# A graph layer on one core: edge lists loaded as one strip per partition, and the payload of a unit stored edge by edge

## The chip, the core and the metric

The kernel runs on one core of one Trainium2 chip. Its engines work side by side and wait for each other by semaphores: TensorE (PE in the profile, its weight loads PEld), VectorE (DVE), ScalarE (ACT), GpSimd (POOL) and SyncE (SP), which only issues DMAs. The metric is the device time in microseconds (us). The kernel before takes 2320.46 us, the median of three runs (2316.43 to 2326.18).

## The reference, cut to what matters

```python
N, E, D, H = 12500, 200000, 128, 512      # nodes, edges (sorted by dst), width, hidden width
h = maximum(layernorm(x), 0)
agg = segment_sum(h[src], dst, N) / maximum(degree, 1)
h = relu(agg @ Wg + h @ Ws + bg)          # 128 -> 128
h = tanh(h @ W1 + b1)                     # 128 -> 512
h = tanh(h @ W2 + b2)                     # 512 -> 512
out = x + (h @ W3 + b3)                   # 512 -> 128
```

## The kernel before, in words

**Table.** A table `h_table` with the normalised rows, each as a high and a low float16 half, is written to device memory in seven chunks: DVE takes the statistics (`norm_stats`, lines 1261 and 1265), ACT and DVE scale, SP stores (line 497). POOL waits for the whole table before it gathers from it.

**Edge lists.** The two lists `src` and `dst` (200,000 int32 each) are wanted with 128 consecutive edges down the partitions, so that column t of `idx_all` and `dst_all` is edge tile t (1563 tiles). ACT loads each list into `stage` as 13 blocks of 128 rows of 128 edges: one DMA for the first 12 blocks (line 1029), one for the 101 whole rows of the last block (line 1032), one for the last 64 edges (line 1034). DVE fills the last block with padding beforehand (lines 1244, 1245). ACT casts to float32 (`cast_stage`, line 1070), PE transposes block by block (line 655), and DVE (`take_idx`, line 1301) and ACT (`take_dst`, line 1076) copy the turned blocks out of PSUM.

**Blocks.** The 12,500 nodes are 49 blocks of 256. The first 32 are summed by gathered rows: POOL issues one indirect DMA per edge tile (line 613), 16 to a step, into a ring of 64 tiles; PE multiplies one-hot matrices (DVE, line 1394) with 19 ring tiles per step (line 704, `sum_tiles`). There are 64 steps. The step s, when its sums are done, lets DVE hand out the indices of step s+3 (`fill_idx`, line 1465), and POOL starts the next 16 gathers. The last 17 blocks are "units", which need no gather: the edges of a unit are ranked and sorted by the group of their source row, and PE multiplies one-hot matrices with the table kept in SBUF.

**A unit.** Its up to 36 columns of edges (UT = 36) and 49 groups (HI = 49) are worked in four parts. `place_edges` writes `hits`, 49 x 36 per partition (line 1486). `load_edges` multiplies `hits` with two payloads (the source's code and the node) into `oh_pay` (line 1502, twice per unit). `scan_places`, `rank_edges` and `spread_ranks` (lines 1515, 1521, 1524, 1532) give each edge its rank as a one-hot matrix. `place_chunk` on PE (line 753) then multiplies, for each of the 36 columns t, the one-hot of the ranks with the 98 payload values (2 payloads x 49 groups) of that column; the 36 matmuls of a unit come in four chunks of 9. ACT takes the result (`take_q`), PE turns it (line 761), and it goes through device memory to all partitions (`spread_codes`). Then `gather_pairs` (lines 780 and 1147) and `sum_unit` (line 795) follow.

**Order.** The order is written out by hand in 17 periods (`PERIOD_STEPS`, `period(n)` on each engine). A period works one unit, 4 or 2 steps and 3 or 2 blocks of dense layers. In a period with 4 steps PE runs chunks 0 and 1 of the next unit after the third step, then layer 3 of a block beside the fourth step, layer 4, and chunks 2 and 3; in a period with 2 steps all four chunks stand around one layer 4. After them come `turn_out` (line 853, waits for ACT's line 1133), `turn_codes` and `sum_unit`. On DVE `load_edges` stands in the first third of a period: after the first step, before the scan, some `match_nodes` (line 1564) and the `residual` (line 1613), which waits for PE's `turn_out`.

**Layout of the payload.** `oh_pay` is laid out payload, group, column. DVE writes it in order; PE reads, for one column t, 98 values that lie 36 values (72 bytes) apart.

## Time and profile before

| | |
|---|---|
| median of three runs | 2320.46 us (2316.43 to 2326.18) |
| the profiled execution, its own time | 2316.57 us |
| its span, first to last instruction | 2314.1 us |
| granted TensorE clock, mean | 0.814 |
| PE busy | 1492.4 us, 64%, 8357 instructions |
| PE weight loads busy | 1115.4 us, 48% |
| DVE busy | 1074.0 us, 46%, 2596 instructions |
| ACT busy | 561.0 us, 24% |
| POOL busy | 989.8 us, 43% |
| DMA | 132.16 MB, mean 57 GB/s |

The table is read with care. Matmuls are pipelined, and a matmul's own duration overlaps the next one's; the distance of two starts is what a matmul costs in a dense row. No engine is busy all the time, so the end is set by a chain that changes engines, and what an edit is worth depends on where it stands in that chain. Idle time before an instruction is put down to a releaser: "issue" means that the profile shows nothing it waited for, and "remote" that the releaser is not known to it. On one core "another core or an unknown queue" in the chain has the same meaning.

### The profile page before, as it was taken

Reading aid. Unit: us, or ns where it says so; the run is one execution under the profiler, and the core shown is the slowest. Engines: PE = TensorE matmul, PEld = TensorE weight load, DVE = VectorE, ACT = ScalarE, POOL = GpSimd, SP = SyncE. Lnnn points to the kernel's source line nnn. Section 1 sums busy time; section 2 is a strip of 40 time slices with the busy share of each in tenths; the row PEclk is TensorE's granted clock in tenths of the full one; section 3 lists DMA queues with packets and bytes.
Section 4 is the critical chain, followed back from the end, with each engine's and each line's share of the span. In section 5 each row is a group of like instructions: output and inputs, shape, how many; then the busy total and the mean of one; then the engine's idle time right before and its main releaser. Section 6 shows DMA issues by size and latency. Waiting matters only on the chain.

```text
span 2314.1 us, 25107 instructions
## 1 busy us (share of the span) xinstructions
PE 1492.4 (64%) x8357; PEld 1115.4 (48%) x8357; DVE 1074.0 (46%) x2596; ACT 561.0 (24%) x1167; POOL 989.8 (43%) x1043
## 2 busy tenths in 40 slices
PE   0021766576767677667776766686766776786678
PEld 0011654354545455455554544454545554564456
DVE  2461845353455454355454625345535552555231
ACT  1350313031213131123131303131313130322132
POOL 7346154635252635352533363534363245225430
PEclk9955977687778888788887878778878786888799
DMA  6231021111121121211122121122121212111210
GB/s 217 76 100 46 17 73 43 53 50 52 58 62 42 46 62 48 64 42 56 50 62 70 32 76 33 48 60 69 33 69 42 63 39 81 27 56 52 69 39 8
DMA packets 86475, 132.16 MB, mean 57 GB/s; under 512 B 23892, under 2 KB 65496, under 8 KB 82648
## 3 DMA queue, kind: packets, MB, share of 16 engines
q0 software_dynamic: 33024, 67.70, 11.0%
q1 hardware_dynamic: 49110, 61.26, 8.2%
q10 hardware_dynamic: 4226, 1.63, 0.3%
q8 instruction: 76, 1.25, 0.2%
q14 instruction: 39, 0.32, 0.0%
HBM read 117.50 MB, written 13.01 MB: 56 GB/s over the span
## 4 chain that ended last, share of the span: by engine, by line
PE 50%; another core or an unknown queue 24%; issue 14%; DVE 8%; ACT 4%; DMA 0%; DVEq 0%; SPq 0%; ACTq 0%
PE banks L829 13%; PE banks L795 11%; PE banks L780 7%; PE banks L814 6%; PE banks L704 5%; PE banks L753 3%; PE banks L841 2%; DVE arena L1261 1%; DVE onehot L1394 1%; PE banks L853 1%; DVE arena L1553 1%; ACT arena L1147 1%; ACT dense L1126 1%; PE banks L732 1%
## 5 line engine op out<-in xcount | busy, mean ns | idle before, releaser
L613 POOL DMA_INDIRECT ring<-h_table,idx_slot x968 | 927.6, 958 | 1239.0 <-DVE idx_slot L1465 890.3
L829 PE MATMUL banks<-dense,w 128*128 128x256 f32 (+1 forms) x1568 | 422.6, 391 | 28.7 <-ACT dense L1126 28.2
L829 PEld LDWEIGHTS banks<-dense,w 128*128 128x128 f32 x1568 | 273.8, 197 | 69.3 <-ACT dense L1126 28.9
L795 PE MATMUL banks<-arena 128*128 128x257 f16 x1666 | 255.8, 316 | 78.5 <-issue 78.0
L1147 ACT CAST arena<-banks 128x512 f16<-128x512 f32 (+1 forms) x425 | 237.9, 579 | 275.2 <-PE banks L780 136.7
L780 PE MATMUL banks<-xin,arena 128*128 128x256 f16 (+1 forms) x1666 | 240.3, 276 | 64.4 <-DVE arena L1553 50.5
L795 PEld LDWEIGHTS banks<-arena 128*128 128x128 f16 x1666 | 183.6, 112 | 147.3 <-issue 103.9
L1564 DVE TENSOR_SCALAR arena<-node,qd 128x256 f16<-128x256 f16 x833 | 173.2, 292 | 171.1 <-remote 84.5
L704 PE MATMUL banks<-ring,onehot 128*128 x1121 | 233.7, 295 | 10.0 <-issue 8.9
L780 PEld LDWEIGHTS banks<-xin,arena 128*128 128x128 f16 (+1 forms) x1666 | 157.6, 98 | 115.6 <-DVE mean_rows L1591 43.4
L841 PE MATMUL banks<-dense,w 128*128 128x256 f32 x392 | 134.5, 469 | 94.7 <-ACT dense L1126 70.8
L1126 ACT ACTIVATE dense<-banks,b2c 128x256 f32<-128x256 f32 (+1 forms) x196 | 93.1, 477 | 383.8 <-remote 204.6
L1613 DVE TENSOR_TENSOR dense<-banks,xblk 128x256 f32<-128x256 f32 x49 | 20.8, 424 | 346.1 <-issue 267.3
L1465 DVE COPY idx_slot<-idx_all 128x16 int32<-128x16 int32 x57 | 9.9, 174 | 341.9 <-PE banks L704 190.4
L814 PE MATMUL banks<-dense,w 128*128 128x256 f32 (+1 forms) x392 | 161.2, 540 | 5.4 <-issue 3.6
L1394 DVE TENSOR_TENSOR onehot<-iota,banks 128x2432 f16<-128x2432 f16 (+1 forms) x61 | 161.9, 2655 | 2.1
L704 PEld LDWEIGHTS banks<-ring,onehot 128*128 128x128 f16 x1121 | 118.6, 106 | 91.5 <-issue 36.1
L853 PE MATMUL banks<-ident,outT 128*128 128x128 f32 x98 | 29.3, 396 | 205.1 <-ACT outT L1133 142.3
L753 PE MATMUL banks<-arena 128*128 128x98 f16 x612 | 120.2, 367 | 51.1 <-issue 46.4
L841 PEld LDWEIGHTS banks<-dense,w 128*128 128x128 f32 x392 | 83.3, 240 | 125.9 <-ACT dense L1126 76.0
L1553 DVE TENSOR_SCALAR arena<-arena,code_ptr 128x768 f16<-128x768 f16 (+1 forms) x272 | 105.9, 449 | 43.8 <-PE banks L780 43.1
L753 PEld LDWEIGHTS banks<-arena 128*128 128x128 f16 x612 | 73.7, 122 | 95.0 <-issue 52.5
(140 smaller groups left out, 1357.3 us busy)
## 6 DMA issues: line engine op xcount, KB each, us to landing
arena<-unit_codes SPq DMA_DIRECT2D x17, 1568.0 KB
ring<-h_table,idx_slot POOLq DMA_INDIRECT x968
xin<-in_x_dram SPq DMA_DIRECT2D x6, 1024.0 KB, 6.1
h_table<-xin SPq DMA_DIRECT2D x6, 1024.0 KB, 3.8
tblk<-h_table SPq DMA_DIRECT2D x48, 128.0 KB
xblk<-in_x_dram SPq DMA_DIRECT2D x48, 128.0 KB
out_dram<-dense SPq DMA_DIRECT2D x48, 128.0 KB
arena<-in_x_dram,arena POOLq DMA_INDIRECT x64
```

Of the source, the lines that this page charges most:

```text
L613: nc.gpsimd.indirect_dma_start(out=ring_tiles[:, k * GT + j, 0:2 * D], out_offset=None, in_=table, in_offset=bass.IndirectOffsetOnAxis(ap= ...
L704: mm = nc.tensor.matmul(main_ps[:, 0:2 * D + 1], onehot[:, s % 2, j, :], ring_column(window_slot(s, lead, j)), start=(j == 0), stop=(j == ...
L753: mm = nc.tensor.matmul(q_ps, oh_rank[:, c % 2, t], oh_pay[:, :, :, c * CT + t].rearrange("p k g -> p (k g)"), start=(c == 0 and t == 0), ...
L780: mm = nc.tensor.matmul(to, wide_l[0:rows, piece % WSLOTS, k, j, :], tab[0:rows, 2 * g + j, :], start=(j == 0), stop=(j == 1))
L795: mm = nc.tensor.matmul(unit_ps[h][:, 0:2 * D + 1], wide[:, (NP + p) % WSLOTS, g - lo, h * P:(h + 1) * P], unit_msgs[:, g, 0:2 * D + 1], s ...
L814: mm = nc.tensor.matmul(l2_ps[c][:, 0:w], w1[:, c * P:(c + 1) * P], h1T[:, 0:w], start=True, stop=True)
L829: mm = nc.tensor.matmul(l3_ps[c][:, 0:w], w2[:, q, c * P:(c + 1) * P], h2T[:, q, 0:w], start=(q == 0), stop=(q == HC - 1))
L841: mm = nc.tensor.matmul(outT_ps, w3[:, q], h3T[:, q], start=(q == 0), stop=(q == HC - 1))
L1147: nc.scalar.copy(unit_msgs[:, 2 * pr:2 * pr + wide_of, 0:2 * D], unit_ps[pr % 2][:, 0:wide_of * 2 * D].rearrange("p (g d) -> p g d", d=2 * ...
L1394: nc.vector.tensor_tensor(onehot[:, b, 0:n], iota16[:].unsqueeze(1).to_broadcast([P, n, P]), held.unsqueeze(2).to_broadcast([P, n, P]), AL ...
L1553: ins = nc.vector.tensor_scalar(wide_l[:, p % WSLOTS, 0:hi - lo, j, :], codes[:, lo * P:hi * P].rearrange("p (g w) -> p g w", w=P), code_p ...
L1564: ins = nc.vector.tensor_scalar(wide[:, (NP + p) % WSLOTS, g - lo], node16[:], qd[:, g:g + 1], None, ALU.is_equal)
```

## The change: what it does

Two things change, and both leave every value that is computed as it was.

**Strips.** A list is loaded as one strip of 13 x 128 = 1664 consecutive edges per partition: one DMA for 120 whole strips, one for the last 320 edges. Both now wait for the padding, which DVE writes over partitions 96 to 127 and all 1664 columns, before them. A block of the stage is now every 13th edge tile, so the copies after the transposes write their 128 columns 13 elements (52 bytes) apart.

**Payload.** `oh_pay` is laid out column, payload, group. PE reads 98 adjacent values for one column. DVE writes with a step of 98 values (196 bytes) from one column to the next.

```diff
-    FULLQ = (E // P) - (IC - 1) * P
-    ODD = E % P
+    STRIP = IC * P
+    FULLQ = E // STRIP
+    ODD = E % STRIP
+    PAD_FROM = FULLQ // 32 * 32
...
+        stage_rows = ring[:, 0:2 * STAGED].bitcast(I32).rearrange("p (k e) -> p k e", k=2)
+        idx_by_chunk = idx_all[:].rearrange("p (q c) -> p c q", c=IC)
+        dst_by_chunk = dst_all[:].rearrange("p (q c) -> p c q", c=IC)
...
-        oh_pay = arena[:, A_PAY:A_OHR].rearrange("p (k g t) -> p k g t", k=2, t=UT)
+        oh_pay = arena[:, A_PAY:A_OHR].rearrange("p (t k g) -> p t k g", k=2, g=HI)
...
-                                          oh_pay[:, :, :, c * CT + t].rearrange("p k g -> p (k g)"),
+                                          oh_pay[:, c * CT + t].rearrange("p k g -> p (k g)"),
...
-                act.dma_start(stage[:, k, 0:IC - 1, :],
-                              a[0:(IC - 1) * P * P].rearrange("(c q e) -> q c e", q=P, e=P)).then_inc(s, 16)
                 act.wait_ge(stage_padded, k + 1)
-                act.dma_start(stage[0:FULLQ, k, IC - 1, :],
-                              a[(IC - 1) * P * P:E - ODD].rearrange("(q e) -> q e", e=P)).then_inc(s, 16)
-                act.dma_start(stage[FULLQ:FULLQ + 1, k, IC - 1, 0:ODD],
-                              a[E - ODD:E].rearrange("(q e) -> q e", q=1)).then_inc(s, 16)
+                act.dma_start(stage_rows[0:FULLQ, k], a[0:E - ODD].rearrange("(q e) -> q e", e=STRIP)).then_inc(s, 16)
+                act.dma_start(stage_rows[FULLQ:FULLQ + 1, k, 0:ODD], a[E - ODD:E].rearrange("(q e) -> q e", q=1)
+                              ).then_inc(s, 16)
...
-                    act.wait_ge(s, 48)
+                    act.wait_ge(s, 32)
...
-                    nc.scalar.copy(dst_all[:, 4 * q * P:(4 * q + n) * P], turn_ps[TB + q][:, 0:n * P]
-                                   ).then_inc(dst_turned, 1)
+                    nc.scalar.copy(dst_by_chunk[:, 4 * q:4 * q + n],
+                                   turn_ps[TB + q][:, 0:n * P].rearrange("p (c q) -> p c q", c=n)).then_inc(dst_turned, 1)
...
-            nc.vector.memset(stage[:, 0, IC - 1, :], 0).then_inc(stage_padded, 1)
-            nc.vector.memset(stage[:, 1, IC - 1, :], OFF).then_inc(stage_padded, 1)
+            nc.vector.memset(stage_rows[PAD_FROM:P, 0], 0).then_inc(stage_padded, 1)
+            nc.vector.memset(stage_rows[PAD_FROM:P, 1], OFF).then_inc(stage_padded, 1)
...
-                    nc.vector.tensor_copy(idx_all[:, lo:hi], turn_ps[q][:, 0:hi - lo]).then_inc(idx_turned, 1)
+                    nc.vector.tensor_copy(idx_by_chunk[:, 4 * q:4 * q + n],
+                                          turn_ps[q][:, 0:n * P].rearrange("p (c q) -> p c q", c=n)).then_inc(idx_turned, 1)
...
-                    ins = nc.vector.tensor_tensor(oh_pay[:, k], hits[:, :, 1:GW],
+                    ins = nc.vector.tensor_tensor(oh_pay[:, :, k].rearrange("p t g -> p g t"), hits[:, :, 1:GW],
                                                   place_ps[:, 1 + k].unsqueeze(1).to_broadcast([P, HI, UT]), ALU.mult)
```

## Rows read from the trace of the kernel before

**Rows 1.** The page's chain that ended last, by engine and line.
```profile
PE 50%; another core or an unknown queue 24%; issue 14%; DVE 8%; ACT 4%; DMA 0%; DVEq 0%; SPq 0%; ACTq 0%
PE banks L829 13%; PE banks L795 11%; PE banks L780 7%; PE banks L814 6%; PE banks L704 5%; PE banks L753 3%; PE banks L841 2%; DVE arena L1261 1%; DVE onehot L1394 1%; PE banks L853 1%; DVE arena L1553 1%; ACT arena L1147 1%; ACT dense L1126 1%; PE banks L732 1%
```

**Rows 2.** Groups by line: count, busy us, mean ns of one, idle before and releasers.
```profile
L753 PE MATMUL banks<-arena 128*128 128x98 f16 x612 | 120.2, 367 | 51.1 <-issue 46.4 <-DVE arena L1532 4.7
```

**Rows 3.** Timeline of PE: start us, us, instructions of one line run together.
```profile
1052.40 0.39 PE L721 MATMUL banks<-ident,tblk 128*128 128x128 f16 x4
1052.62 0.39 PE L732 MATMUL banks<-ident,mean_rows 128*128 128x128 f32 x2
...
1178.82 0.63 PE L721 MATMUL banks<-ident,tblk 128*128 128x128 f16 x4
1179.25 0.64 PE L732 MATMUL banks<-ident,mean_rows 128*128 128x128 f32 x2
...
1374.23 3.54 PE L753 MATMUL banks<-arena 128*128 128x98 f16 x18
```

**Rows 4.** Busy time in stretches; the third number from the end: PE's granted clock.
```profile
1374.20:1377.20 3.00, 3.00 (x17) 2.06 (x16) 2.76 (x2) 0.47 (x1) 2.35 (x3) 0.50 0.19 49
1052.40:1053.00 0.60, 0.60 (x10) 0.58 (x8) 0.00 (x0) 0.00 (x0) 0.00 (x0) 1.00 0.00 0
1178.80:1179.40 0.60, 0.60 (x7) 0.58 (x5) 0.50 (x3) 0.00 (x0) 0.00 (x0) 0.50 0.00 0
```

**Rows 5.** Timeline, a period with 4 steps; in brackets idle before and releaser.
```profile
1126.72 3.55 PE L753 MATMUL banks<-arena 128*128 128x98 f16 x18
1128.91 0.17 DVE L1465 COPY idx_slot<-idx_all 128x16 int32<-128x16 int32 x1
1148.61 0.94 POOL L613 DMA_INDIRECT ring<-h_table,idx_slot  x1 [0.30 <-issue]
1149.58 2.93 PE L841 MATMUL banks<-dense,w 128*128 128x256 f32 x6 [10.29 <-issue]
1153.71 3.52 PE L753 MATMUL banks<-arena 128*128 128x98 f16 x18
1153.91 0.47 ACT L1133 ACTIVATE outT<-banks,b3c 128x256 f32<-128x256 f32 x1 [0.79 <-PE banks L841]
```

**Rows 6.** Timeline of a period with 2 steps: PE, POOL and ACT.
```profile
1036.43 3.54 PE L753 MATMUL banks<-arena 128*128 128x98 f16 x18
1036.95 0.95 POOL L613 DMA_INDIRECT ring<-h_table,idx_slot  x1 [0.30 <-issue]
1040.34 0.47 ACT L1133 ACTIVATE outT<-banks,b3c 128x256 f32<-128x256 f32 x1 [16.17 <-remote]
```

**Rows 7.** Groups of DVE by line and shape, over the whole run.
```profile
L1502 DVE TENSOR_TENSOR arena<-arena,banks 128x1764 f16<-128x1764 f16 x34 | 67.2, 2019 | 0.0
L1524 DVE TENSOR_REDUCE banks<-arena 128x36 f32<-128x1764 f16 x17 | 59.8, 3521 | 0.6
L1509 DVE CAST arena<-banks 128x49 f16<-128x49 f32 x17 | 6.1, 360 | 0.0
L1580 DVE COPY counts<-banks 128x1 f32<-128x1 f32 x34 | 5.2, 153 | 73.8 <-PE banks L795 73.8
```

**Rows 8.** Timeline of DVE: the residual behind a unit's payload and scan.
```profile
1099.81 0.42 DVE L1613 TENSOR_TENSOR dense<-banks,xblk 128x256 f32<-128x256 f32 x1 [9.65 <-issue]
```

**Rows 9.** Timeline of the start: ACT's queue, DVE and POOL.
```profile
2.03 11.78 ACTq L1032 DMA_DIRECT2D ring<-in_src_dram  x1
28.74 0.25 DVE L1274 RECIPROCAL arena<-arena 128x16 f32<-128x16 f32 x1 [17.00 <-issue]
40.87 0.18 DVE L1265 BATCH_NORM_AGGREGATE arena<-arena 128x2 f32<-128x6 f32 x1 [1.21 <-issue]
120.90 2.08 DVE L1301 CAST idx_all<-banks 128x512 int32<-128x512 f32 x4
143.05 0.94 POOL L613 DMA_INDIRECT ring<-h_table,idx_slot  x1 [59.45 <-DMA h_table<-xin]
```

More of the change, by code:

```diff
@@ L1297, in take_idx @@
                 for q in range(TB):
-                    lo = 4 * q * P
-                    hi = min(lo + 4 * P, IC * P)
+                    n = min(4, IC - 4 * q)
                     dve.wait_ge(turned, q + 1)
-                    nc.vector.tensor_copy(idx_all[:, lo:hi], turn_ps[q][:, 0:hi - lo]).then_inc(idx_turned, 1)
+                    nc.vector.tensor_copy(idx_by_chunk[:, 4 * q:4 * q + n],
+                                          turn_ps[q][:, 0:n * P].rearrange("p (c q) -> p c q", c=n)).then_inc(idx_turned, 1)
                 dve.wait_ge(idx_turned, TB)
```

## The prediction

> **What bounds the kernel now.** I read the chain of waits first. PE holds 50% of it, an unknown releaser 24%, "issue" 14%, DVE 8% [rows 1]. The reader is to see that no single line rules: the dense layer L829 has 13%, the matmuls that place a unit's edges, L753, have 3%, about 69 us of 2314. Then the groups by line: L753 has 612 matmuls and 120.2 us of busy time [rows 2]. So by the chain some 51 us of L753 lie beside something that ends later.
>
> Then PE's timeline, for what one matmul costs in a dense row. Eighteen of L753 take 3.54 us from the first start to the last end; less the last one's own length (3.54 - 0.37 = 3.17 us for 17 distances) a matmul costs 187 ns [rows 2, 3]. That stretch ran at half clock (0.50, which is 1.2 GHz) [rows 4]; at full clock eighteen take 3.55 us, the same [rows 5]. So these matmuls do not follow PE's clock. A matmul with 128 adjacent float16 columns does: four of L721 are (1052.62 - 1052.40)/4 = 55 ns apart at full clock and (1179.25 - 1178.82)/4 = 107 ns at half clock [rows 3, 4]. L753 has fewer columns, 98, and differs in that they are read 72 bytes apart. I take the step as the cause.
>
> Last, what stands around L753, by the timelines of two periods. In a period with 4 steps DVE hands out indices at 1128.91, POOL issues 16 gathers until 1148.61 + 0.94 = 1149.55, and PE, after chunks 0 and 1 and layer 3, stands idle for 10.29 us until 1149.58 [rows 5]. In a period with 2 steps ACT's L1133 sits idle 16.17 us, with an unknown releaser, and starts at 1040.34, 2.4 us after POOL's run of gathers ended (1036.95 + 0.95 = 37.90); PE's placing matmuls ended at 1036.43 + 3.54 = 1039.97, inside that wait [rows 6]. I read this as: while POOL issues a run of gathers, hand-overs between the other engines come late and are caught up when the run ends. The start of a run is set by the end of a step, and the placing matmuls in front of a run's end can't move that end.
>
> **The change part by part.** The sum is made against the profiled execution's own time, 2316.6 us (3.9 us under the median of 2320.5).
>
> *Reads in order by PE.* With 98 adjacent values a matmul should cost what L721 costs, 55 ns at full clock and 107 ns at half [rows 3, 4]: the weight load of 128 columns is the same, and the columns are fewer. The saving is 187 - 55 = 132 ns or 187 - 107 = 80 ns; for a mean clock near that of the whole run I take 108 ns. The upper bound is 612 x 108 = 66 us; the lower is 0, if the distance isn't due to the step. How much counts:
> - Chunks 2 and 3 of the ten periods with 4 steps (1153.71 to 1157.23): ACT's output is ready at 1153.91 + 0.47 = 1154.38, so PE is what everybody waits for, and the saving is on the path [rows 5]. 10 x 18 x 108 ns = 19.4 us.
> - Chunks 0 and 1 there: the wait of 10.29 us behind them covers them [rows 5]. Of 10 x 1.94 = 19 us I count 6, since an earlier layer 3 passes one more hand-over before they become late.
> - All four chunks in the six periods with 2 steps: covered by the wait that ends at 1040.34 [rows 6]. 0 of 6 x 36 x 108 ns = 23 us.
> - The first unit, placed at the start, where DVE paces the chunks: 2 us of 3.9.
>
> Together -27 us. What is late next is POOL's run, which starts where it did.
>
> *Writes with a step by DVE.* 34 instructions of 1764 elements, 2.02 us each today, 67.2 us in all [rows 7]. No row has such a write of this size. From below: no slower, 2.02 us. From above: L1509 writes 49 float16 values 74 bytes apart and takes 360 ns, where one value takes 153 (L1580); (360 - 153)/48 = 4.3 ns per element, so 0.15 + 1764 x 4.3 ns = 7.7 us [rows 7]. Between them L1524, which reads the same 1764 float16 values with a step of 74 bytes, takes 3.52 us, 2.0 ns per element [rows 7]. I take that one, being nearest in size, layout and step: +1.5 us each, +3.0 us per unit. Behind it on DVE stand the scan, the node matches and the residual, which is idle for 9.65 us before it starts; the seventeen periods have 9.3 to 10.0 us there, of which one row stands for all [rows 8]. So sixteen units cost nothing, and if the cover were gone 16 x 3.0 = 48 us. The first unit is placed in a stretch where DVE is never idle: +3 us.
>
> The Trainium skill, page "Vector Engine (DVE) Microarchitecture Reference", section "Measured stream behaviour on trn2", gives 1.71 to 2.51 ns per element for a destination that hops at every element, against 1.05 in order; by it one L1502 would be an estimated 3.1 to 4.5 us, +2.2 to +5 us per unit, which the same idle time covers. It speaks against the change, but less than L1509 does. No trace of before shows the operation itself.
>
> *Strips.* ACT issues six list DMAs today. The one for 101 rows takes 11.78 us, the one of dst a like time, and DVE, which needs ACT's root for the first table chunk, is idle 17.00 us until 28.74 [rows 9]. With four DMAs, two of them of 120 long rows, the issue may be as quick as 0.2 to 0.7 us each or as slow as today's 11.78; I take quick. The gain is at most those 17.00 us. But DVE then runs one instruction every 1.4 us (0.18 busy after 1.21 idle) while POOL issues its first 64 gathers [rows 9], and the 17 us won are partly spent at that pace: 17/1.4 = 12 short instructions, worth about 3 us at full pace. Between 3 and 17 I take 5. It is on the path, for POOL waits for the table until 143.05, idle 59.45 us [rows 9]. The load itself now waits for the padding, two memsets of 1664 columns in place of 128, some 3 us by DVE's other rates; DVE has nothing else to do then, and the lists are wanted only after the second table chunk: 0.
>
> The turned blocks are copied with a step of 52 bytes. DVE's four copies take 2.08 us [rows 9]; at 2.0 ns per element 1664 x 2.0 + 0.6 = 3.9, +1.8 us, at 4.3 ns +5.7, at no penalty 0. I take 1.8 on DVE and 1 on ACT, whose copies stand beside it; both engines are full there.
>
> *Sum.* -27 + 3 - 5 + 1.8 + 1 = -26 us: 2290 us.
>
> **The rivals.**
> - *All of L753 is on the path.* The chain's 3% speaks for more than I count: 69 us of 120 on the chain, times 108/187, is 40 us. If the late hand-overs move with PE's work, all 66 us count and the start gives its 17: 2317 - 66 - 17 + 6 = 2240. Against it are the waits behind chunks 0 and 1 [rows 5, 6].
> - *Everything is covered.* If the run of gathers that begins at the fourth step hides chunks 2 and 3 too (it begins about when they do), what is left is the start and what shifts there: -27 becomes -5, and the sum 2312. For it: the same waits [rows 6]; against: PE runs densely from 1153.71 on.
> - *The stepped write decides: slower.* At 4.3 ns per element L1502 takes 7.7 us, 11.4 us more per unit, above the 9.65 us of idle time [rows 7, 8]. The point is 2.02 + 9.65/2 = 6.8 us for one L1502; beyond it DVE is late for the residual and, behind it, for the next indices, so for POOL's run. At 7.7 it is 16 x 1.8 = 29 us, the first unit 11, the copies 8: 2317 + 48 - 27 - 5 = 2333. Against it: L1509 is so short that its 360 ns may be a fixed cost, and L1524 has the same step without it.
> - *The step isn't what costs.* L753 stays at 187 ns, and only the DVE costs and the start remain: 2317 + 3 + 3 - 5 = 2318.
>
> **How the numbers follow.** A measurement here tells 0.5%, 11.6 us, from no change. Chances: the forecast 0.47, all on the path 0.20, everything covered 0.19, the stepped write 0.09, the step isn't the cause 0.05. The likeliest has its own range of 2272 to 2304, from the 3 to 17 us of the start, 0 to 19 us for chunks 0 and 1, and the half clock. The range over the cases runs from 2245, near all on the path, to 2318, and leaves out the slower case and the lowest edge. Faster by over 0.5% (under 2309): the first two whole and a quarter of "covered" (0.05), 0.72. Within 0.5%: the rest of "covered" and the case without effect, 0.19. Slower: 0.09.
>
> **What would show it.** The distance of L753's matmuls (eighteen in 1.0 to 2.0 us instead of 3.5) at either clock; L1502's mean near 3.5 us, below 6.8; the idle time before L1613 shorter by what L1502 grew, not gone; the idle time before L841 in periods with 4 steps longer by up to 2 us; DVE's idle time of 17.00 us at the start gone, and POOL's first table gather before 143. Wrong it would be if L753 kept its 187 ns, if DVE became busy without a gap up to L1613, or if PE's idle time grew by all that L753 gave back.

## The result, and the profile after

The change makes the kernel slower. After it takes 2343.22 us (median of 10 runs, 2335.63 to 2350.27), before 2317.51 us on the same chip (10 runs, 2313.65 to 2326.18): ratio of the two 1.0105, 95% interval 1.0088 to 1.0121 (the bare medians give 1.0111). The profiled execution of after took 2345.64 us, its span 2343.3 us, at a mean clock of 0.800.

The page of after, engines and the chain that ended last:

```profile
PE 1404.0 (60%) x8357; PEld 1070.4 (46%) x8357; DVE 1292.0 (55%) x2596; ACT 564.6 (24%) x1167; POOL 989.2 (42%) x1043
...
PE 43%; another core or an unknown queue 31%; issue 11%; DVE 9%; ACT 4%; DMA 1%; DVEq 0%; SPq 0%; ACTq 0%
```

PE is 88 us less busy than the 1492.4 us of before and DVE 218 us more, yet DVE's part of the chain grew by one point only. The part that grew is the unknown releaser, from 24% to 31% [rows 1]: some 170 us that no engine's work accounts for. That is the line to follow.

The groups by line and shape of after (busy us, mean ns of one, idle time before and its releasers):

```profile
L1504 DVE TENSOR_TENSOR arena<-arena,banks 128x1764 f16<-128x1764 f16 x34 | 285.6, 8610 | 0.0
L758 PE MATMUL banks<-arena 128*128 128x98 f16 x612 | 46.5, 240 | 58.3 <-issue 48.0 <-DVE arena L1534 10.2
L1135 ACT ACTIVATE outT<-banks,b3c 128x256 f32<-128x256 f32 x49 | 23.2, 473 | 299.9 <-remote 263.1 <-issue 25.0 <-PE banks L846 11.9
L1157 ACT COPY q_sb<-banks 128x98 f32<-128x98 f32 x17 | 4.1, 239 | 110.8 <-remote 104.5 <-PE banks L758 6.3
```

The placing matmuls (L753 before, L758 after) fell from 120.2 to 46.5 us busy [rows 2]. The stepped write (L1502, now L1504) went from 2.02 to 8.61 us [rows 7]. And ACT's copy of the placed payloads (L1155, now L1157), 17 times in the program, stands idle for 110.8 us, where L1155 had 44.1 in before.

**Where the time is lost.** The spans of the two profiled executions differ by 29.2 us (the medians by 25.7). I cut both traces at the start of DVE's instruction that writes `hits`, once per unit, and take the distances; "the next hits" below means this instruction for the next unit:

| stretch | before | after | |
|---|---|---|---|
| start, to the first unit's hits | 283.7 | 279.1 | -4.6 |
| first unit | 70.3 | 78.3 | +8.0 |
| five periods with 4 steps (hits at 708, 841, 1278, 1410 and 1848 us of before) | 661.7 | 690.4 | +28.7 |
| four other periods with 4 steps | 522.5 | 525.1 | +2.6 |
| six periods with 2 steps | 528.2 | 526.0 | -2.2 |
| last unit to the end, the last two periods | 247.7 | 244.5 | -3.2 |
| sum | 2314.1 | 2343.3 | +29.2 |

The table says that the loss is no general slowness: it is a mean of 5.7 us in each of five periods (3.6 to 7.9), and 8 us once.

**One of the five, before.** Timelines of POOL, DVE, ACT and PE of the kernel before (start, length, line, count, idle time before and its releaser):

```profile
779.39 0.94 POOL L613 DMA_INDIRECT ring<-h_table,idx_slot  x1 [7.22 <-DVE idx_slot L1465]
...
790.37 0.39 PE L704 MATMUL banks<-ring,onehot 128*128 x2
...
798.95 0.94 POOL L613 DMA_INDIRECT ring<-h_table,idx_slot  x1 [0.30 <-issue]
...
802.83 0.17 DVE L1465 COPY idx_slot<-idx_all 128x16 int32<-128x16 int32 x1 [17.25 <-remote]
803.81 0.94 POOL L613 DMA_INDIRECT ring<-h_table,idx_slot  x1 [3.92 <-DVE idx_slot L1465]
807.91 0.24 ACT L1155 COPY q_sb<-banks 128x98 f32<-128x98 f32 x1 [2.86 <-issue]
```

POOL issues the third run of 16 gathers from 779.39 on. PE ends the fourth step's sums at 790.37 + 0.39 = 790.76, 11.4 us into the run, but DVE learns of it only at 802.83, after the run ended (799.89). The fourth run starts at 803.81, and ACT's copy at 807.91, early in it, waits 2.86 us.

**The same one, after:**

```profile
783.85 0.94 POOL L618 DMA_INDIRECT ring<-h_table,idx_slot  x1 [9.65 <-DVE idx_slot L1467]
...
792.35 0.39 PE L709 MATMUL banks<-ring,onehot 128*128 x2
...
795.55 0.97 PE L758 MATMUL banks<-arena 128*128 128x98 f16 x18
...
795.90 0.22 DVE L1467 COPY idx_slot<-idx_all 128x16 int32<-128x16 int32 x1 [5.86 <-remote]
...
809.29 0.47 ACT L1135 ACTIVATE outT<-banks,b3c 128x256 f32<-128x256 f32 x1 [14.33 <-remote]
809.82 0.69 PE L858 MATMUL banks<-ident,outT 128*128 128x128 f32 x2 [13.29 <-issue]
...
823.37 0.94 POOL L618 DMA_INDIRECT ring<-h_table,idx_slot  x1 [0.30 <-issue]
...
829.65 0.24 ACT L1157 COPY q_sb<-banks 128x98 f32<-128x98 f32 x1 [19.89 <-remote]
829.75 0.42 DVE L1615 TENSOR_TENSOR dense<-banks,xblk 128x256 f32<-128x256 f32 x1 [29.17 <-remote]
829.95 0.47 PE L766 MATMUL banks<-ident,q_sb 128*128 128x128 f32 x1 [19.45 <-ACT q_sb L1157]
```

The sums now end 792.74 - 783.85 = 8.9 us into the run, and this hand-over gets through: DVE hands the indices out at 795.90, while POOL is still issuing. So POOL goes on without a stop. Its third and fourth run are one run of 32 gathers, 783.85 to 824.31. PE has placed everything by 796.5, but ACT's `outT` waits 14.33 us and its copy 19.89 us more, until 829.65, 5.3 us after the run's end. Before, the copy came 807.91 - 802.83 = 5.1 us after the fourth step's hand-out; now it comes 33.8 us after. In the five periods the next hits come 25.7 to 26.0 us after the last gather of the fourth run; in before 16.0 to 17.2 us. The joined runs end 1 to 5 us earlier, counted from the period's start, and what stands behind the placed payloads ends 9 us later, counted from the run's end: 4 to 8 us lost per period. Counted from the third run's start, the next hits come after 66.2 to 66.5 us in place of 60.2 to 61.3; that is 26.7 of the 28.7 us. `outT` itself comes here at 809.29, 4.6 us after the first of the second sixteen gathers (804.65), so it doesn't wait for the end of the joined run; the copy and the residual do.

### The profile page after: what moved, and what is told of

Same layout as the page of the kernel before. It is cut to its first block, busy times and chain, and to the rows that moved or that the text cites. A ratio compares the mean times of both kernels' runs of the same rounds, so it can differ in the third digit from the quotient of the medians.

```text
span 2343.3 us, 25105 instructions
## 1 busy us (share of the span) xinstructions
PE 1404.0 (60%) x8357; PEld 1070.4 (46%) x8357; DVE 1292.0 (55%) x2596; ACT 564.6 (24%) x1167; POOL 989.2 (42%) x1043
## 3 DMA queue, kind: packets, MB, share of 16 engines
q8 instruction: 76, 1.25, 0.2%
## 4 chain that ended last, share of the span: by engine, by line
PE 43%; another core or an unknown queue 31%; issue 11%; DVE 9%; ACT 4%; DMA 1%; DVEq 0%; SPq 0%; ACTq 0%
PE banks L834 11%; PE banks L800 10%; PE banks L785 7%; PE banks L819 6%; PE banks L709 4%; DVE arena L1263 1%; DVE onehot L1396 1%; ACT arena L1149 1%; ACT dense L1128 1%; PE banks L858 1%; PE banks L846 1%; DVE arena L1555 1%; DVE arena L1504 1%; ACT outT L1135 1%
## 5 line engine op out<-in xcount | busy, mean ns | idle before, releaser
L834 PEld LDWEIGHTS banks<-dense,w 128*128 128x128 f32 x1568 | 267.9, 194 | 68.8 <-ACT dense L1128 30.5
L1504 DVE TENSOR_TENSOR arena<-arena,banks 128x1764 f16<-128x1764 f16 x34 | 285.6, 8610 | 0.0
L800 PE MATMUL banks<-arena 128*128 128x257 f16 x1666 | 234.4, 303 | 51.8 <-issue 51.8
L709 PE MATMUL banks<-ring,onehot 128*128 x1121 | 238.7, 298 | 24.5 <-issue 23.2
L800 PEld LDWEIGHTS banks<-arena 128*128 128x128 f16 x1666 | 176.8, 107 | 106.7 <-issue 69.2
L858 PEld LDWEIGHTS banks<-ident,outT 128*128 128x128 f32 x98 | 12.9, 184 | 278.5 <-ACT outT L1135 180.5
L846 PEld LDWEIGHTS banks<-dense,w 128*128 128x128 f32 x392 | 84.2, 243 | 89.3 <-issue 58.3
```

The lines of the kernel that those rows point to most:

```text
L709: mm = nc.tensor.matmul(main_ps[:, 0:2 * D + 1], onehot[:, s % 2, j, :], ring_column(window_slot(s, lead, j)), start=(j == 0), stop=(j == ...
L800: mm = nc.tensor.matmul(unit_ps[h][:, 0:2 * D + 1], wide[:, (NP + p) % WSLOTS, g - lo, h * P:(h + 1) * P], unit_msgs[:, g, 0:2 * D + 1], s ...
L834: mm = nc.tensor.matmul(l3_ps[c][:, 0:w], w2[:, q, c * P:(c + 1) * P], h2T[:, q, 0:w], start=(q == 0), stop=(q == HC - 1))
L846: mm = nc.tensor.matmul(outT_ps, w3[:, q], h3T[:, q], start=(q == 0), stop=(q == HC - 1))
L1504: ins = nc.vector.tensor_tensor(oh_pay[:, :, k].rearrange("p t g -> p g t"), hits[:, :, 1:GW], place_ps[:, 1 + k].unsqueeze(1).to_broadcas ...
```

## The experiments

Each ratio is to the kernel before on the same chip; the kernels of one group ran on one chip, those of the last on two (the "more gathers" kernels on the second). The medians of before differ by chip (2288.78 to 2320.8 us), so only ratios are compared across groups. "Merged" counts, in the profiled execution, the runs of 30 and more gathers that POOL issues without a stop, after the first 500 us (the first 64 gathers and a run of 32 near 400 us are joined in before too).

| kernel | median us | ratio (95%) | merged |
|---|---|---|---|
| strips_only | 2314.36 | 0.9977 (0.9963 to 0.9991) | 0 |
| read_only | 2333.13 | 1.0067 (1.0045 to 1.0089) | 5 |
| write_only | 2321.74 | 1.0018 (0.9996 to 1.0041) | 0 |
| payload_only | 2352.12 | 1.0154 (1.0119 to 1.0188) | 5 |
| read_first | 2314.75 | 1.0114 (1.0083 to 1.0145) | 5 |
| read_last | 2280.26 | 0.9965 (0.9948 to 0.9983) | 0 |
| after_late_fill | 2278.97 | 0.9960 (0.9939 to 0.9981) | 0 |
| read_late_fill | 2265.95 | 0.9898 (0.9867 to 0.9929) | 0 |
| strips_late_fill | 2343.30 | 1.0102 (1.0075 to 1.0129) | 0 |
| own_hits_late_fill | 2296.25 | 0.9908 (0.9876 to 0.9940) | 0 |
| stepped_read | 2334.56 | 1.0056 (1.0037 to 1.0075) | 5 |
| stepped_read_late_fill | 2297.26 | 0.9895 (0.9867 to 0.9923) | 0 |
| after_peel1 | 2323.55 | 1.0156 (1.0127 to 1.0185) | 5 |
| after_peel2 | 2330.47 | 1.0164 (1.0144 to 1.0185) | 5 |
| after_peel3 | 2328.68 | 1.0168 (1.0145 to 1.0191) | 5 |
| stepped_read_peel1 | 2314.21 | 1.0107 (1.0090 to 1.0124) | 5 |
| more_gathers_16 | 2335.25 (one run) | before: 2296.14 | 5 |
| more_gathers_32 | 2351.91 (one run) | before: 2296.14 | 5 |

**First group: the parts alone.** strips_only is after with the payload's layout, read and write as before. payload_only is the other half of the change. read_only and write_only take the strips and one side of the payload each, so the placed payloads are other values than the reference's, and the branch that repeats the work for a general graph is switched off:

```diff
-        oh_pay = arena[:, A_PAY:A_OHR].rearrange("p (t k g) -> p t k g", k=2, g=HI)
+        oh_ord = arena[:, A_PAY:A_OHR].rearrange("p (k g t) -> p k g t", k=2, t=UT)
+        oh_col = arena[:, A_PAY:A_OHR].rearrange("p (t k g) -> p t k g", k=2, g=HI)
...
-                                          oh_pay[:, c * CT + t].rearrange("p k g -> p (k g)"),
+                                          oh_col[:, c * CT + t].rearrange("p k g -> p (k g)"),
...
-                    ins = nc.vector.tensor_tensor(oh_pay[:, :, k].rearrange("p t g -> p g t"), hits[:, :, 1:GW],
+                    ins = nc.vector.tensor_tensor(oh_ord[:, k], hits[:, :, 1:GW],
```

This is read_only against after; write_only takes `oh_ord` in the first and `oh_col` in the second of the two uses.

> Only the strips (list loads, padding, copies after the transposes); the payload is as before. The trace of the changed kernel has POOL's first table gather at 138.5 us where it was 143.1, so theory A (the strips are a small gain, carried unchanged to the end) expects about 4.6 us less than before, 2313, with that gather near 138.5. Theory B (the strips do harm later, by the copies' step) expects 2318 to 2325.

> Strips, and PE reads 98 adjacent values per column, but DVE still writes in order as before, so the values land in the wrong places and the repeat over all blocks that a wrong edge count would start is switched off; every other instruction is as in the changed kernel. This is the reads' gain without the writes' cost. Theory A (the gain of the placing matmuls reaches the end, 20 to 66 us): 2250 to 2293. Theory B (a faster placing lets the fourth step of a period finish while POOL still issues its third run of gathers, the two runs merge into one of some 40 us, and the hand-overs behind turn_out wait for its end): 2300 to 2325, with POOL runs of 32 gathers and gaps of 13 us before turn_out in about five periods.

> Strips, and DVE writes with the step of 98 values, but PE still reads with its step of 36 from that memory, so the values are again misplaced, and the repeat is switched off. This is the writes' cost without the reads' gain. DVE has 13.2 us more per unit (16.8 for 4.0), and had 9.65 us of idle time before the residual. Theory A (the excess over the idle time reaches the end): 16 x 3.5 + 13 - 5 = about +64, 2381. Theory B (DVE has further idle time behind the residual that takes it up, only the first unit pays): 2325 to 2335. Theory C (the whole cost is on the path): 2317 + 17 x 13 = 2540.

> Only the payload's layout (stepped writes and reads in order), list loads as before. If the two parts add up, this is the changed kernel without the strips' gain of 4.6 us: 2348. If the strips shift the periods into a worse phase of POOL's runs, it is below 2343.

The strips gain a little, as expected. read_only has the merged runs of its theory B, but at 2333 us lies above B's 2325; write_only, at 2322, lies just below its theory B, and payload_only, at 2352, 4 us above what the sum of the parts gives. The surprise is read_only: the faster reads alone, with DVE's write at its old speed, cost 0.9% against strips_only. The slow write costs 0.4%. It is the part that was to gain that loses, and only the two kernels with PE's in-order reads have merged runs. By the same cuts the five periods take 657.9 us in strips_only, 658.4 in write_only, 689.6 in read_only and 686.1 in payload_only; the first unit takes 71.4, 77.7, 68.7 and 78.3. So the five periods belong to the reads and the 8 us of the first unit to the write.

**Second group: which reads, and is it the merging?** read_first reads in order for chunks 0 and 1 only, read_last for chunks 2 and 3 only (DVE writes as before; values and general branch as in read_only). The two "late fill" kernels hand out the fourth step's indices behind the residual, so that POOL's third run ends before the fourth can begin; after_late_fill is otherwise after, read_late_fill otherwise read_only.

The edit of read_first (read_last has `c >= 2`), and that of the late fill (DVE's `step` and its calls in `period`):

```diff
-                                          oh_pay[:, c * CT + t].rearrange("p k g -> p (k g)"),
+                                          (oh_col[:, c * CT + t].rearrange("p k g -> p (k g)") if c < 2 else oh_ord[:, :, :, c * CT + t].rearrange("p k g -> p (k g)")),
...
-            def step(s):
+            def step(s, fill=True):
 
                 dve.wait_ge(seg_done, s - 2)
-                if 2 * (s + 3) < GROUPS:
+                if fill and 2 * (s + 3) < GROUPS:
...
-                    step(steps[3])
+                    step(steps[3], fill=False)
                 residual(PLACE[blocks[-1]])
+                if len(steps) == 4 and 2 * (steps[3] + 3) < GROUPS:
+                    fill_idx(steps[3] + 3, (steps[3] + 3) % 4)
```

> As read_only, but PE reads adjacent values in chunks 0 and 1 alone, stepped in 2 and 3. Chunks 0 and 1 stand before the fourth step, so theory B expects the merged runs in the same five periods and a time at or above that of read_only: 2333 to 2350. If the harm came with chunks 2 and 3 it would be near strips_only, 2314.

> As read_only, but PE reads adjacent values in chunks 2 and 3 alone. They stand behind the fourth step, so theory B expects no merged run beyond the one at 400 us, and the gain of two chunks in ten periods, up to 19 us under strips_only: 2295 to 2312. If the harm came with chunks 2 and 3 it would be near 2333.

> The changed kernel, but in periods with 4 steps DVE hands out the indices of the fourth step (which start POOL's fourth run) behind the residual of the period's last block instead of at the step's start. Theory B (the cost of the fast placing is POOL's third and fourth run merging, which makes turn_out and the taking of the unit's result wait 13 and some 17 us): no run of 32 gathers but the one at 400 us, five periods shorter by 5 to 9 us each, 2300 to 2318. Theory A (the cost is the stepped write on DVE): no change, 2343, or more, as gathers start later.

> read_only with the same later hand-out. Theory B: the gain of the reads appears, 2285 to 2305, with no run of 32 gathers but the one at 400 us. Theory A (the fast reads cost in another way, on PE or in the clock): stays near 2333.

Chunks 0 and 1 stand in front of the fourth step's sums, and with them alone the runs merge and the time is lost (1.0114). Chunks 2 and 3 stand behind, nothing merges, and they gain next to nothing: 0.9965, where strips_only, on another chip, had 0.9977, and the intervals overlap. With the runs kept apart both kernels are faster than before. Taken as ratios, all four lie in the ranges of theory B. Timelines of read_late_fill, the same period:

```profile
778.05 0.97 PE L759 MATMUL banks<-arena 128*128 128x98 f16 x18
...
786.02 0.94 POOL L619 DMA_INDIRECT ring<-h_table,idx_slot  x1 [0.30 <-issue]
791.20 0.95 POOL L619 DMA_INDIRECT ring<-h_table,idx_slot  x1 [4.24 <-DVE idx_slot L1468]
...
786.68 0.69 PE L859 MATMUL banks<-ident,outT 128*128 128x128 f32 x2 [7.66 <-ACT outT L1136]
...
789.79 0.24 ACT L1158 COPY q_sb<-banks 128x98 f32<-128x98 f32 x1 [3.16 <-remote]
...
789.89 0.42 DVE L1616 TENSOR_TENSOR dense<-banks,xblk 128x256 f32<-128x256 f32 x1 [8.24 <-remote]
790.23 0.17 DVE L1468 COPY idx_slot<-idx_all 128x16 int32<-128x16 int32 x1
```

PE turns `outT` at 786.68, while the last gather of the third run is issued. Then POOL is silent for 4.24 us, and in that gap ACT's copy (3.16 us of idle time, not 19.89), the residual and the hand-out pass. The payloads then go on beside the fourth run. The write's own price shows here too: the ratios of after_late_fill and read_late_fill differ by 0.6%, some 14 us. The profiled spans differ by 2286.2 - 2264.8 = 21.4 us, 9.5 of it in the first unit, but that execution of after_late_fill was 9 us slower than its median.

**Third group: the control, and ways to write in order.** strips_late_fill puts the late fill on the old payload. stepped_read lets DVE write in order and read `hits` with a step of 74 bytes; own_hits computes the comparison a second time in the new order and multiplies that. Neither leaves anything out. The edits of stepped_read, and then of own_hits_late_fill, against after:

```diff
-                    ins = nc.vector.tensor_tensor(oh_pay[:, :, k].rearrange("p t g -> p g t"), hits[:, :, 1:GW],
-                                                  place_ps[:, 1 + k].unsqueeze(1).to_broadcast([P, HI, UT]), ALU.mult)
+                    ins = nc.vector.tensor_tensor(oh_pay[:, :, k], hits[:, :, 1:GW].rearrange("p g t -> p t g"),
+                                                  place_ps[:, 1 + k].unsqueeze(2).to_broadcast([P, UT, HI]), ALU.mult)
```

```diff
+                nc.vector.tensor_tensor(oh_pay[:, :, 1], iota16[:, 0:HI].unsqueeze(1).to_broadcast([P, UT, HI]),
+                                        place_ps[:, 0].unsqueeze(2).to_broadcast([P, UT, HI]), ALU.is_equal
+                                        ).then_inc(oh_pay_ready, 1)
+                dve.wait_ge(oh_pay_ready, 2 * n + 1)
...
+                    ins = nc.vector.tensor_tensor(oh_pay[:, :, k], oh_pay[:, :, 1],
+                                                  place_ps[:, 1 + k].unsqueeze(2).to_broadcast([P, UT, HI]), ALU.mult)
```

> Control: strips_only with the later hand-out of the fourth step's indices. The other four of this kind had ratios to the kernel before of 0.996 (changed kernel, late) and 0.990 (read_only, late). No runs merge in strips_only, so theory B expects the later hand-out by itself to be worth little: a ratio of 0.993 to 1.002. Theory C (the later hand-out is a gain of its own, for instance because the taking of the unit's result no longer meets a run of gathers, and the reads had little part in it): 0.985 to 0.992.

> Correct values. The changed kernel with the later hand-out and with a payload that DVE makes in its final order: a second set of hits is computed column by column into the payload's place (no step), then multiplied twice in place. Three instructions of about 2.0 us (the in-order rate of the two multiplications of before) for two of 8.4: 6.0 against 16.8 us per unit. Expected ratio 0.989 to 0.993, between read_late_fill (0.990, which writes for 4.0 us) and after_late_fill (0.996). If DVE's writes don't matter once the runs are apart: 0.996.

> Correct values. The changed kernel, but DVE writes the payload in order and reads the hits with their step of 74 bytes instead, as the reduction over the same hits does, which takes 3.52 us. Expected 3.5 us each, 7.0 us per unit for 16.8. No later hand-out, so theory B expects the merged runs in five periods and a ratio near read_only's, 1.005 to 1.010. Theory A (the stepped write was the harm): 0.995 or less.

> As stepped_read with the later hand-out. Theory B: runs apart again, ratio 0.989 to 0.993, like own_hits_late_fill within the interval.

Three of four came as expected; the control did not. The late fill alone makes the old payload 1.25% slower than strips_only (ratios from two chips). DVE and POOL of strips_late_fill show why:

```profile
811.29 0.42 DVE L1615 TENSOR_TENSOR dense<-banks,xblk 128x256 f32<-128x256 f32 x1 [0.93 <-PE banks L858]
811.63 0.17 DVE L1467 COPY idx_slot<-idx_all 128x16 int32<-128x16 int32 x1
...
812.60 0.94 POOL L618 DMA_INDIRECT ring<-h_table,idx_slot  x1 [9.78 <-DVE idx_slot L1467]
```

and of strips_only:

```profile
806.62 0.17 DVE L1467 COPY idx_slot<-idx_all 128x16 int32<-128x16 int32 x1 [17.32 <-remote]
...
811.68 0.42 DVE L1615 TENSOR_TENSOR dense<-banks,xblk 128x256 f32<-128x256 f32 x1 [0.42 <-issue]
...
807.61 0.94 POOL L618 DMA_INDIRECT ring<-h_table,idx_slot  x1 [4.00 <-DVE idx_slot L1467]
```

With the old reads chunks 2 and 3 stand in the gap between the runs and hold the residual back until 811.3; an index hand-out behind it comes 29.3 us after the third run's start in place of 23.5, and so does the fourth run. With the reads in order the chunks are done inside the third run, the residual comes right after it (8.24 us of idle time, not 0.93), and the hand-out behind it loses little. So the late fill is no gain by itself, nor are the faster reads; on this one chip the reads alone are at 1.0056 (stepped_read), the late fill alone at 1.0102 (strips_late_fill), and both together at 0.9895 (stepped_read_late_fill).

What one write of 1764 values costs, in write_only, stepped_read and own_hits_late_fill (two groups), each from the groups by line and shape:

```profile
L1505 DVE TENSOR_TENSOR arena<-arena,banks 128x1764 f16<-128x1764 f16 x34 | 285.5, 8608 | 0.0
```

```profile
L1504 DVE TENSOR_TENSOR arena<-arena,banks 128x1764 f16<-128x1764 f16 x34 | 117.8, 3509 | 0.0
```

```profile
L1508 DVE TENSOR_TENSOR arena<-arena,banks 128x1764 f16<-128x1764 f16 x34 | 66.2, 1989 | 0.6
L1503 DVE TENSOR_TENSOR arena<-iota,banks 128x1764 f16<-128x1764 f16 x17 | 35.0, 2060 | 0.0
```

The step costs 6.6 us on the write's side and 1.5 us on the read's; a second comparison in order is no dearer than the read with a step (3 x 2.0 against 2 x 3.5 us).

**Last runs: why these five?** In after, the fourth step's sums end 8.9 to 9.0 us into the third run in nine periods with 4 steps, but in four of them (third runs at 563, 1144, 1723 and 2168 us) the hand-over still comes 22.8 to 22.9 us into the run, and nothing merges. POOL pauses 1.13 us in front of one gather in 64, and this pause lies in the third run of exactly the five: 785.92, 922.8, 1362.9, 1499.6, 1946.1. The four "peel" kernels rotate POOL's loop by 16, 32 or 48 gathers (`PEEL` is 1, 2 or 3); the two "more gathers" kernels repeat the first 16 or 32 gathers, to shift POOL's count of DMAs (shown for 16).

```diff
-            with pool.Fori(1, GROUPS // RG) as i:
-                for k in range(0, RG, 2):
-                    gather_pair(i * (RG // 2) + k // 2, k)
+            for pair in range(RG // 2, RG // 2 + PEEL):
+                gather_pair(pair, 2 * pair % RG)
+            with pool.Fori(1, GROUPS // RG - 1) as i:
+                for p in range(PEEL, PEEL + RG // 2):
+                    gather_pair(i * (RG // 2) + p, 2 * p % RG)
-            for pair in range(GROUPS // RG * (RG // 2), GROUPS // 2):
+            for pair in range((GROUPS // RG - 1) * (RG // 2) + PEEL, GROUPS // 2):
```

```diff
+            for p in range(1):
+                pool.wait_ge(idx_ready, p + 1)
+                for j in range(2 * GT):
+                    nc.gpsimd.indirect_dma_start(
+                        out=ring_tiles[:, 2 * p * GT + j, 0:2 * D], out_offset=None, in_=table,
+                        in_offset=bass.IndirectOffsetOnAxis(ap=idx_slot[:, p, j:j + 1], axis=0),
+                    ).then_inc(spared, 16)
+            pool.wait_ge(spared, 1 * 2 * GT * 16)
```

> The kernel after, with POOL's gather loop rotated: the first 16 gathers stand in front of the loop and the loop passes begin 16 gathers later. Why five of the nine third runs merge with the fourth and the others don't is open: the fourth step's sums end 8.9 us after the third run's start in all of them. In the five, POOL's third run has a pause of 1.13 us after its first gather (49 gathers into a pass of the loop); in the others it has none. Theory (the pass of the loop decides): the pause now falls in the second or the fourth run of a period, no third run has it, no runs merge, and each of the five periods is about 8 us shorter: ratio 0.990 to 0.998 to the kernel before. Rival (the periods themselves decide, by what the other engines do in them): the same five merge, ratio 1.008 to 1.013.

> The kernel after, gather loop rotated by 32 gathers. Theory (the pass decides): the pause falls in the third run of the four periods that stay apart today, counted from the second hand-out of a period with 4 steps; these merge (three or four pairs), the five of today don't, ratio about 1.000 to 1.008. Rival (the periods decide): the same five merge, 1.008 to 1.013.

> The kernel after, gather loop rotated by 48 gathers. Theory (the pass decides): as with 16, the pause falls in second and fourth runs, none merge, ratio 0.990 to 0.998. Rival (the periods decide): the same five merge, 1.008 to 1.013.

> Payload written in order by DVE, which reads hits with a step (3.5 us per instruction in place of 8.4), and the gather loop rotated by 16. Theory (the pass decides): no merging, and 14 us less than the kernel after with the same rotation, since the stepped write is gone: ratio 0.986 to 0.993. Rival (the periods decide): the same five merge, 1.004 to 1.008, as without the rotation.

> The kernel after, with POOL's first 16 table gathers issued twice (same indices, same place), so that every later gather stands 16 further in POOL's count of DMAs; the start is some 22 us longer for it, so the periods are what counts, not the time. The rotations of the loop did not move the pause of 1.13 us: it stays before every 64th DMA by count, in the third run of the same five periods, and the same five merged. Theory (the pause, by count of DMAs, is what lets the hand-over through): the pause now falls in second and fourth runs, none merge, and the five periods together take 640 to 660 us in place of 690. Rival (the periods decide, by what the other engines do in them): the same five merge, 675 to 690 us.

> The kernel after, with POOL's first 32 table gathers issued twice, the start some 44 us longer. Theory (the pause by count decides): it falls in the third run of the other periods with 4 steps; these merge (their fourth step's indices 10 to 14 us after the third run's start in place of 22.7), the five of today don't. Rival (the periods decide): the same five merge and the others don't.

The same five merged in all six. The first two gathers of a third run, in after_peel2 and in more_gathers_16:

```profile
779.83 0.94 POOL L618 DMA_INDIRECT ring<-h_table,idx_slot  x1 [7.30 <-DVE idx_slot L1470]
781.91 0.94 POOL L618 DMA_INDIRECT ring<-h_table,idx_slot  x1 [1.14 <-issue]
```

```profile
789.78 0.94 POOL L619 DMA_INDIRECT ring<-h_table,idx_slot  x1 [3.62 <-DVE idx_slot L1477]
791.86 0.94 POOL L619 DMA_INDIRECT ring<-h_table,idx_slot  x1 [1.14 <-issue]
```

Neither the loop nor the count of DMAs moves the pause: it stays with the second gather into the ring's last fourth. So the loop and the count are out as causes, but the pause and the period were never parted, and which of the two lets the hand-over through stays open.

All traces together, those with the late fill left out, say how early is early enough. In the 55 of these periods that merged, the fourth step's sums ended 8.9 to 10.6 us into the third run; in the 20 that did not (before, strips_only, write_only, read_last), 11.35 to 13.05 us. The point lies between. In the four other periods it made no difference: in 46 of 60 the sums ended before 10.6 us, and the hand-over came 22.6 to 23.0 us into the run in all 60.

The ratios of the peel kernels (1.0156 to 1.0168, and 1.0107 for stepped_read_peel1) lie above those without the rotation (1.0105 and 1.0056) and above the rival's ranges; they ran on a chip where before takes 2290.86 us, and whether the rotation or the chip makes that difference was not tried. With 32 gathers more the five periods take 669 us in place of 690 although they merge, in one profiled execution. The harm of the merging is all there: from the third run's start to the next hits it is 66.0 to 67.3 us. What is shorter lies ahead of it: POOL's idle time before the third run is 3.5 to 3.6 us in four of the five, in after 6.4 to 9.7. Why is open.

## Why the prediction was wrong, step by step

- **The distance of the placing matmuls: right, and somewhat shorter than predicted.** Predicted 55 ns at full clock and 107 at half, from L721. Measured (0.97 - 0.20)/17 = 45 ns at a granted clock of 1.00 and, eighteen in 1.68 us at 0.50, about 80 ns. The 187 ns of before were the same at both levels. The stretches with their granted clock (third number from the end), of before (eighteen in 3.55 us, [rows 5]), then of after, with the row at half clock:

```profile
1126.80:1129.80 3.00, 3.00 (x18) 1.76 (x17) 1.15 (x6) 1.21 (x4) 0.00 (x0) 1.00 0.04 11
```

```profile
795.50:796.60 1.10, 1.02 (x19) 0.82 (x17) 0.63 (x5) 0.00 (x0) 0.80 (x2) 1.00 0.23 60
1167.80:1169.60 1.80, 1.80 (x21) 1.72 (x19) 1.54 (x2) 0.51 (x2) 1.42 (x2) 0.50 0.16 36
1167.85 1.68 PE L758 MATMUL banks<-arena 128*128 128x98 f16 x18
```

  The Trainium skill, page "SBUF — State Buffer", section "Door 1: The DMA port swizzle", says that SBUF has lines of 16 bytes and that each access that crosses to a new line pays; reads 72 bytes apart cross at every value, and the trace agrees in kind: 1.9 ns per value with the step, at either clock, 0.46 without at full clock.
- **"The placing matmuls in front of a run's end can't move that end": the step that failed.** Sixteen gathers take as long as before, but a run ends there only if the next indices are not yet handed out. That depends on whether the sums behind the placing matmuls end before or after the point up to which a hand-over still passes, in the five periods between 10.6 and 11.35 us into the run. In before they ended there after 11.4 to 13.0 us, in after 8.9 to 9.0 us. The prediction had seen both facts, the late hand-overs in a run and the placing matmuls in front of the fourth step, and priced the move only as a saving of 0 to 1.94 us. "What is late next is POOL's run, which starts where it did" is the same mistake: the hand-out came 12.1 us after the third run's start in place of 23.4, the fourth run followed without a gap, and that was the harm. Cost: +28.7 us in five of the ten periods with 4 steps and +2.6 in four others, where -25.4 were put for chunks 0 to 3 of all ten.
- **Chunks 2 and 3, -19.4 us: mis-sized.** They were on no path worth the name. read_last, with these alone, is at 0.9965, strips_only at 0.9977: some 3 us, hardly told from nothing. They follow the fourth step's hand-out, so an earlier end of them moves only what runs beside the fourth run of gathers. In four of the five periods ACT's copy comes some 2 us earlier (26.3 to 26.5 us after the third run's start; 28.1 to 28.6 in four periods of strips_only), in the fifth it is late (36.1 us); the next hits gain a mean of 1 us (59.0 for 60.0). Where the hand-out stands behind them, they are on the path, as the pair of late fills shows.
- **The periods with 2 steps, 0 us: right** (528.2 to 526.0 us).
- **The stepped write: its size wrong, its cover right by luck.** I took 3.5 us and gave 7.7 as the upper bound; it is 8.6, or 16.71/2 = 8.36 us apart in a pair. The row of the small L1509 (4.3 ns per value) was the near one, not L1524, whose step is on the read's side: stepped_read has exactly that and takes 3.51 us. (8.36 - 0.15)/1764 is 4.7 ns per value. The threshold of 6.8 us was wrong too, since it stopped at the residual: DVE is busy without a gap up to it, one of the prediction's signs of being wrong, and yet little is lost there. Behind the residual stands a second idle stretch. DVE in after, and then in strips_only:

```profile
751.87 0.42 DVE L1615 TENSOR_TENSOR dense<-banks,xblk 128x256 f32<-128x256 f32 x1
752.84 0.18 DVE L1467 COPY idx_slot<-idx_all 128x16 int32<-128x16 int32 x1 [0.56 <-PE banks L709]
```

```profile
747.99 0.42 DVE L1615 TENSOR_TENSOR dense<-banks,xblk 128x256 f32<-128x256 f32 x1 [9.38 <-issue]
752.12 0.17 DVE L1467 COPY idx_slot<-idx_all 128x16 int32<-128x16 int32 x1 [3.70 <-PE banks L709]
```

  The cover is 9.38 + 3.70 = 13.1 us, and the write takes 2 x (8.36 - 2.02) = 12.7 of it. Of the spans, write_only against strips_only is 2319.7 - 2315.2 = +4.5 us, and the ratios differ by 0.4%, some 9 us; 6.3 us are in the first unit, where I had put 3 and DVE has no idle time. The rival "the stepped write decides" had the outcome's sign and a price of 2333, but what it describes costs 5 to 9 us, not 48.
- **The strips, -5 us: right.** ACT issues the two long loads in 0.60 and 0.33 us, DVE's 17.00 us of idle time are 0.38, and most of it is lost again by the time POOL's first 64 gathers are out (84.8 us, before 83.6): POOL's first table gather stands at 138.46, before at 143.05 [rows 9]. DVE's stepped copies take 3.02 us where 3.9 was expected. Start of after:

```profile
1.16 1.45 DVE L1246 MEMSET ring<- 32x1664 int32 x1 [1.16 <-PEq L1776]
2.63 0.60 ACTq L1035 DMA_DIRECT2D ring<-in_src_dram  x1
4.38 0.33 ACTq L1035 DMA_DIRECT2D ring<-in_dst_dram  x1
...
11.69 0.25 DVE L1276 RECIPROCAL arena<-arena 128x16 f32<-128x16 f32 x1 [0.38 <-ACT arena L1043]
...
114.97 3.02 DVE L1302 CAST idx_all<-banks 128x512 int32<-128x512 f32 x4
...
138.46 0.94 POOL L618 DMA_INDIRECT ring<-h_table,idx_slot  x1 [53.69 <-DMA h_table<-xin]
```

- **The other rivals.** "Everything is covered" (2312) is near what the placing matmuls gain where nothing merges and no hand-out is moved: read_last. "All on the path" (2240) needs the gap between the runs kept and the hand-out behind the placing matmuls; read_late_fill, at 0.9898 or about 24 us, goes a third of that way. The step is what the matmuls cost, so the last rival is out.

Two versions that compute all of it beat both kernels: stepped_read_late_fill (0.9895) and own_hits_late_fill (0.9908). Their gain is near the 26 us predicted for the change, but for another reason: it needs the hand-out moved as well. (What the fast reads are worth there shows best against strips_late_fill: 1.0102 to 0.9895.)

## What to carry to other kernels

Work that is hidden behind a wait isn't free to speed up. Ask what its earlier end lets start, and whether that start now falls into a stretch in which signals come late; here a saving of 2.5 us joined two runs of DMAs that had had a gap. In before the hand-out passed in that gap and `outT`, the copy and the residual in the first 4.6 us behind it; in the joined run the copy and the residual waited for its end. When an engine's cover is measured, follow it to the next instruction that another engine waits for, not to the first one that has idle time in front. And a step in an operand is priced from a row with the step on the same side, read or write.

## What was not expected of the hardware

- A write by DVE of 1764 float16 values 196 bytes apart, one operand in PSUM, takes 8.4 to 8.6 us (4.7 ns per value), the same values read 74 bytes apart and written in order 3.5 us, all in order 2.0 us. The Trainium skill, page "Vector Engine (DVE) Microarchitecture Reference", section "Measured stream behaviour on trn2", has 2.50 to 2.51 ns at most for a destination that steps, taken with 4-byte words in SBUF; the measurement here is nearly twice that and decides for this operation.
- While POOL issues a run of gathers, an instruction of another engine can stand idle for 14 to 20 us before a hand-over reaches it (`outT` 14.33, the copy 19.89 us in after). The hand-out of before comes 2.9 us behind the run's end and the copy of after 5.3 us; `outT` comes inside the joined run, 25.4 to 29.7 us after its start in after. Sums that end 8.9 to 9.0 us into a run are handed over 3.2 to 5.3 us later in five periods and 13.9 to 14.0 us later in four; those that ended 11.35 us or more into it were handed over only when the run was done, in every trace whose hand-out stands at the step's start. Why is open.
- POOL pauses 1.13 us in front of one gather in 64 (14 times in the 968 of every trace), and neither the loop's place nor 16 or 32 more DMAs move it from the second gather into the ring's last fourth.
